# Relative attention: one pipeline step more between position scores and scores, and the DMA queue issues each write ahead of the previous tile's reads

**Trace summary.** One profiled execution on the slowest core, in us unless ns is written; L12 is line 12 of the kernel. 1 busy time (PEld: TensorE's weight loads), 2 busy tenths in 40 slices (PEclk: granted clock), 3 DMA queues, 4 the chain that ended last, 5 costly groups with the idle time before them and its releaser, 6 DMA issues.

```text
span 2219.2 us, 65325 instructions
## 1 busy us (share of the span) xinstructions
PE 1705.9 (77%) x21901; PEld 1448.3 (65%) x21965; DVE 1486.1 (67%) x3807; ACT 1306.5 (59%) x4126; POOL 1490.4 (67%) x2112
## 2 busy tenths in 40 slices
PE   4888888899998667787877799998400089999990
PEld 3777777688886545565555588886300089999990
DVE  3666666588886976666666588886700057777776
ACT  3777777466665866666666477775221156666660
POOL 7999999477775766677666466665378845555550
PEclk9999999899998989999999799997555589999995
DMA  9500000000000005555555100000011111111118
GB/s 302 98 2 2 2 2 4 11 18 18 18 17 6 1 30 172 160 169 170 170 162 166 42 19 19 19 18 1 1 49 52 51 45 50 49 50 50 50 46 232
DMA packets 116212, 141.15 MB, mean 64 GB/s; under 512 B 14449, under 2 KB 90802, under 8 KB 115634
## 3 DMA queue, kind: packets, MB, share of 16 engines
q1 hardware_dynamic: 107442, 119.39, 19.0%
q0 software_dynamic: 8448, 17.58, 2.4%
HBM read 72.39 MB, written 64.54 MB: 62 GB/s over the span
## 4 chain that ended last, share of the span: by engine, by line
PE 47%; POOL 23%; DMA 12%; DVE 9%; issue 5%; ACT 2%; SPq 1%; POOLq 0%; DVEq 0%; ACTq 0%
POOL root L542 11%; PE bank L1097 11%; PE bank L1250 7%; PE bank L1236 6%; DMA arena<-pos_dram 6%; POOL sorted_rows L570 6%; PE bank L1105 5%; DMA pos_dram<-arena 5%; PE bank L1193 4%; PE bank L1152 3%; DVE arena L996 3%; POOL rstd L516 2%; PE bank L1134 2%; PE bank L1198 2%; PE bank L1268 2%
## 5 line engine op out<-in xcount | busy, mean ns | idle before, releaser
L694 ACT ACTIVATE arena<-bank 128x512 f32<-128x512 f32 x384 | 230.5, 600 | 205.4 <-PE bank L1236 205.3
L1250 PE MATMUL bank<-v,arena 128*64 128x64 f32 x8192 | 301.4, 228 | 0.0
L1250 PEld LDWEIGHTS bank<-v,arena 128*64 128x64 f32 x8192 | 265.7, 140 | 40.0 <-issue 31.8
L1097 PE MATMUL bank<-xn,arena 128*128 128x128 f32 x2176 | 268.2, 277 | 1.0 <-ACT arena L744 1.0
L1236 PE MATMUL bank<-w_sb,arena 128*128 128x128 f32 x1536 | 247.3, 284 | 24.1 <-POOL arena L536 18.7
L542 POOL TENSOR_TENSOR root<-ss,half 128x20 f32<-128x20 f32 x64 | 262.3, 4098 | 0.0
L1097 PEld LDWEIGHTS bank<-xn,arena 128*128 128x128 f32 x2176 | 256.6, 194 | 1.2 <-issue 1.2
L1236 PEld LDWEIGHTS bank<-w_sb,arena 128*128 128x128 f32 x1536 | 167.6, 143 | 100.0 <-POOL arena L536 46.2
L664 ACT COPY v<-bank 64x64 f32<-64x64 f32 x1024 | 216.1, 211 | 20.0
L562 POOL TENSOR_TENSOR held<-half 128x1 f32<-128x1 f32 x200 | 89.6, 448 | 187.1 <-DVE o_sb L888 136.6
L536 POOL TENSOR_TENSOR arena<-arena,mx 128x1024 f32<-128x1024 f32 x64 | 121.8, 1902 | 127.9 <-DVE mx L1001 127.9
(11 more groups left out here) (175 smaller groups left out, 4549.0 us busy)
## 6 DMA issues: line engine op xcount, KB each, us to landing
pos_dram<-arena SPq DMA_DIRECT2D x64, 512.0 KB, 4.1
arena<-pos_dram SPq DMA_DIRECT2D x128, 256.0 KB, 3.8
sorted_rows<-arena SPq DMA_DIRECT2D x4, 2244.0 KB, 24.9
arena<-sorted_rows SPq DMA_DIRECT2D x136, 66.0 KB, 1.8
ctx_sb<-in_ctx_in SPq DMA_DIRECT2D x128, 64.0 KB, 1.8
arena<-y_tok SPq DMA_DIRECT2D x32, 256.0 KB, 4.2
w_sb<-in_w SPq DMA_DIRECT2D x3, 2048.0 KB, 14.7
out<-x_sb SPq DMA_DIRECT2D x16, 256.0 KB, 3.5
```

Of the source, the lines that this page charges most:

```text
L694: act.activation(pT[:, k % 2, half * HALF:(half + 1) * HALF], bank[:, 7, :], ACT.Exp, scale=SCALE).then_inc(s["pT_out"], 1)
L1097: mm = pe.matmul(bank[:, 1 + 2 * (k % 2) + n, c * P:(c + 1) * P], w_now[:, k % 2, n, c * P:(c + 1) * P], rows_T[:, k, :], start=True, stop ...
L1250: mm = pe.matmul(half_rows(pv_ps, b)[:, g * PVW:g * PVW + PVN], pT[:, k % 2, g * P + b * S:g * P + (b + 1) * S], v2[:, k, b * PVB + g * PV ...
```

**Old kernel.**

- time, median of 3 runs: 2219.23 us (2218.72 to 2220.18)
- the profiled execution: 2221.22 us, its span 2219.2 us
- busy share of the span: TensorE 77%, GpSimd 67%, VectorE 67%, ScalarE 59%
- write to `pos_dram`, issue to landing: 4.1 us (median), 64 of them
- read back to `shift_sb`, issue to landing: 3.8 us (median), 128 of them
- chain that ended last: reads from `pos_dram` 6%, writes to it 5%, the addition (L996) 3%

**Reference program.**

```python
def _relative_shift(x):
    b, h, s, _ = x.shape
    x = jnp.pad(x, ((0, 0), (0, 0), (0, 0), (1, 0)))
    x = x.reshape(b, h, s + 1, s)
    return x[:, :, 1:, :].reshape(b, h, s, s)
...
content_score = jnp.einsum('bhsp,bhtp->bhst', q + u, k)
pos_score = jnp.einsum('bhsp,htp->bhst', q + v, pos)
pos_score = _relative_shift(pos_score)
score = (content_score + pos_score) / jnp.sqrt(jnp.float32(P))
weights = jax.nn.softmax(score, axis=-1)
out = jnp.einsum('bhst,bhtp->bhsp', weights, val)
```

**Modification.** The lag of everything from the values on grows by one in sublayer "d", so that scores come three iterations behind position scores instead of two. SyncE's step for a tile is split: `pos_write` keeps the lag 4, and `pos_back`, with lag 5, issues the reads. In each iteration the write of tile t+1 stands ahead of the reads of tile t. The waits in the two parts are those of before, and no buffer is added.

```diff
-        "d": Sublayer("d", SHIFT_SIGNALS + POS_SIGNALS, dict(ln=0, xn=1, f1=2, qk=3, pos=4, v=5, kbd=5, s=6, pt=7, pv=8, o=9, out=10, resid=10), 2 * tiles, bias=True, before="c"),
+        "d": Sublayer("d", SHIFT_SIGNALS + POS_SIGNALS, dict(ln=0, xn=1, f1=2, qk=3, pos=4, back=5, v=6, kbd=6, s=7, pt=8, pv=9, o=10, out=11, resid=11), 2 * tiles, bias=True, before="c"),
...
-                    def pos_trip(t, k, q):
-                        T = t + u.base
+                    def pos_write(t, k, q):
                         sp.wait_ge(u.sem["pos_out"], t + 1)
                         at_least(sp, pos_ld[k], 32 * q)
                         rows = pos_dram[k].rearrange("(r n) -> r n", n=ROW)
                         sp.dma_start(rows[:, H:ROW], pos_sb[:, k % 2, :]).then_inc(pos_st[k], 16)
+
+                    def pos_back(t, k, q):
                         at_least(sp, u.sem["biased_scores"], t - 1)
                         sp.wait_ge(pos_st[k], 16 * q + 16)
                         for b in range(SEQ):
                             base = b * S * ROW + HK
                             back = pos_dram[k][base:base + S * HK].rearrange("(r n) -> r n", n=HK)
                             sp.dma_start(shift_sb[b * S:(b + 1) * S, k % 2, :], back).then_inc(pos_ld[k], 16)
-                    pipeline(sp, [(pos_trip, u.lags["pos"])], tiles)
+                    pipeline(sp, [(pos_write, u.lags["pos"]), (pos_back, u.lags["back"])], tiles)
```

**Estimate beforehand.** A memory round trip was taken to bound relative attention; without the write's landing, 5.45 us a tile was expected, as other bounds meet the loop. 63 x 0.7 = 44 us, less some 2, gave 42 us and 2177 us (2153 to 2205).

**After the run.** New time over old: 0.966, so faster.

The changed kernel takes 2144.24 us (median; 2142.72 to 2145.96) beside 2219.7 us of the kernel before: a ratio of 0.966, 95% interval 0.9643 to 0.9677, or 75.5 us less. The profiled execution took 2145.96 us, its span is 2144.0 us.

The account below looks back on a forecast made before the run.

Parts of the forecast that it names:

- the pace before: Relative-attention stage, kernel before: 6.15 us a tile on average, from the starts of the writes of 64 tiles, 834.9 to 1222.2 us.
- the pace after: Relative-attention stage, changed kernel: 5.45 us a tile expected, above a loop of two tiles at 5.3 and engine bounds of 5.0.
- the deeper pipeline: Cost of the added iteration, taken off the 44 us gain in relative attention: some 2 us.
- chain of waits: Relative attention before: reads, addition, position scores, eviction, write landing, next reads' start, 12.67 us for two tiles with gaps.
- slower outcome: Relative attention: reads queue behind the whole write, 6.5 us a tile, about 2231 us with one more iteration; slower given 0.04.
- its own sum: Gain in relative attention: 63 x 0.7 = 44 us, less some 2 us, so 42 us and 2177 us.
- a guess between bounds: Relative attention: TensorE busy 5.0 us a tile; addition, maximum and subtraction 5.0 us plus handovers; 5.45 us expected.
- The contention term: Relative attention's DMA queue: reads issued behind the next tile's write take an estimated 1.7 us more.
- the forecast loop: Relative attention, loop of two tiles after the change: 12.67 - 4.13 + 1.7 + 0.3 = 10.5 us, 5.3 a tile.
- The way to the other side: Relative attention's DMA queue: reads queue behind the whole write, loop again 12.67 + 0.3 us, about 2231 us; slower given 0.04.

**Why the prediction was wrong.**

The prediction was 2177 us (2153 to 2205); 2144.24 us was measured. The direction held, and so did the reason for it: the write's landing left the loop that set the pace. The sizes of the pace before and of the pace after were off, and both made the gain too small.

**The main cause.** Before, each write's landing stood in a loop of two tiles: reads land, addition, position scores of the tile two ahead, eviction, write lands, next reads are issued; 12.6 us for two tiles. The change puts one more iteration between position scores and scores, and lets the reads wait behind the next write's issue, by which time their own write has landed. The steps between reads fell from 6.36 to 5.13 us a tile, 77.6 us in 63 steps, of which 75.5 reached the end. From the last read to the end of the execution it is 995.4 us instead of 992.6, about the 2 us that were forecast for the deeper pipeline. With the reads taken out altogether after the second tile, the changed kernel took 2143.37 us beside 2144.24 us: nothing of the reads or of the waits for them is left on the path.

**Neither part does it alone.** The prediction treated the change as one. With the deeper lag alone the kernel took 2215.75 us beside 2217.82 (ratio 0.9981 to 1.0003): the loop through the addition was open, but write, landing and reads in sequence filled 6.4 us of the queue's time, since each write, issued right behind reads, then needed 5.0 us to land. With the queue's order alone it took 2423.55 us: the reads of a tile then wait for the next tile's write, whose position scores wait for the addition just before, a loop of one tile with 9.5 us in it.

**The pace before (a step that failed).** The prediction took 6.15 us a tile from the first and last start in a row of writes, 387.3 us over 63 steps, although its chain of waits gave 6.33 (12.67 / 2; the rows of that chain, from addition to addition, add up to 12.59). The row counted 62 writes, because it began at 830 us, behind the first two; 62 writes are 61 steps, 6.35 us. All 64 writes run from 823.1 to 1222.2 us, 6.33 us a tile, and the reads give 6.36. That made the gain 63 x 0.21 = 13 us too small. For its slower outcome, 2231 us, the prediction counted from 6.33; for its gain, from 6.15. With 6.33 in both, its own sum would have given 2166 us, still 22 us above the measured time.

**The pace after (the step that cost most).** The prediction said 5.45 us a tile, a guess between bounds of TensorE (5.0) and of addition, maximum and subtraction (5.0 and handovers). Measured: 5.13, another 63 x 0.32 = 20 us. 44 + 13 + 20 = 77 us, the difference by the reads. TensorE's 5.0 us came from a stretch with a granted clock of 0.98; after the change, at 1.00, its work is 0.944 x 5.13 = 4.84 us a tile. The pace of 5.13 is that of a loop of one tile: addition 1.91, handover 0.17, position scores (L1225) to the end of the weighing (L1251) 2.25, handover 0.1, residual (L1030) and heads 0.70, then the next addition at 1012.39 us. The changed kernel:

```profile
1007.25 1.90 DVE L997 TENSOR_TENSOR arena<-bank,arena 128x1024 f32<-128x1024 f32 x1
1007.34 0.66 PE L1237 MATMUL bank<-w_sb,arena 128*128 128x128 f32 x4 [0.28 <-POOL arena L537]
...
1009.33 0.69 PE L1225 MATMUL bank<-arena 32*64 32x256 f32 x16
...
1010.42 1.15 PE L1251 MATMUL bank<-v,arena 128*64 128x64 f32 x32
...
1011.69 0.29 DVE L1030 TENSOR_TENSOR x_sb<-x_sb,bank 128x128 f32<-128x128 f32 x1 [0.86 <-PE bank L1251]
```

With the addition, from the third tile on, made over half of the heads only, about 0.9 us shorter, the kernel took 2122.54 us, 4.83 us a tile, with TensorE busy 99% of the stage. With the row maximum 0.53 us shorter it took 2142.32 us, so the path through maximum and subtraction isn't the limit alone. That path (addition, maximum, subtraction, TensorE from the probability transposes to the end of the weighing, residual, heads) makes a loop of two tiles of 10.27 us, also 5.13 a tile, and TensorE does wait for the subtraction (L537) in the lines above. Whether it held the pace as well stays open: no run shortened the loop of one tile without shortening this one too.

The trace of the kernel before had nearly this number. VectorE there:

```profile
1001.32 1.93 DVE L996 TENSOR_TENSOR arena<-bank,arena 128x1024 f32<-128x1024 f32 x1 [0.65 <-DMA arena<-pos_dram]
...
1008.24 1.88 DVE L996 TENSOR_TENSOR arena<-bank,arena 128x1024 f32<-128x1024 f32 x1 [1.71 <-DMA arena<-pos_dram]
...
1013.91 1.92 DVE L996 TENSOR_TENSOR arena<-bank,arena 128x1024 f32<-128x1024 f32 x1 [0.49 <-DMA arena<-pos_dram]
```

From one addition to the next are 6.92 us, of which 1.71 are the wait that the change removes: 5.21 us are left. The next interval gives 5.67 - 0.49 = 5.18. Over all 63 intervals of the stage the median of this difference is 5.21 us and the mean 5.27.

**The contention term.** It was estimated at 1.7 us more for the reads; their median landing went from 3.8 to 4.2 us. This had no effect on the time, since another loop had taken over. But it made the forecast loop, 10.5 us for two tiles or 5.3 a tile, look close: with 0.4 in its place it is 12.67 - 4.13 + 0.4 + 0.3 = 9.2 us, 4.6 a tile. By the page "DMA: Bandwidth & Descriptors" of the Trainium skill, section "Queues, rings and completion order", descriptors are consumed in ring order on each DMA engine. The write's landing agrees: 3.0 us ahead of the reads, 5.0 us right behind them. The same page, section "Two DMAs through the same engine are not ordered", says that a dependent transfer has to wait for the first one's completion semaphore. The changed kernel keeps that wait for a tile's own write, one iteration later, when it is long past (3.0 us to landing in a step of 5.13). No run here left that wait out.

**The way to the other side.** The prediction named reads that queue behind the whole write, 6.5 us a tile and 2231 us. It didn't come: the reads, with a 512 KB write ahead of them, landed in 4.2 us.

**What to carry to other kernels.**

When a wait is taken out of a software pipeline, read the next limit from the trace of before: take the interval between two runs of the instruction that waited, less its wait, over many tiles. Here that gave 5.21 us (median) for a measured 5.13. It holds only if the change really removes the wait: with the deeper lag alone the wait stayed, at 6.38 us a tile. When a pace is worked out from a row, divide by that row's own steps, and look whether its window covers the stage: a row of 62 writes has 61 steps, whatever the number of tiles.

This round trip through memory needed both distance in tiles and a queue that doesn't stop at a landing. Draw every loop with its number of tiles before splitting such a change: here one part alone gave nothing and the other cost 206 us (2423.55 - 2217.82), the two together saved 75.

**What the hardware showed that I had not expected.**

- The landing of the same 512 KB write depends on its place in the queue (medians): 4.1 us in the kernel before, 5.0 us right behind the reads, 3.0 us ahead of them, and 2.6 us with the reads left out. Reads behind a write paid only 0.4 us.
- TensorE's work closed up almost fully: 0.94 busy at 5.13 us a tile, 0.995 at 4.83. The page "Perfetto Trace Analysis" of the Trainium skill, section "Identifying the Most-Contended Engine", warns against matmul busy share as a measure of distance to the limit. Here the measurement differs: the share did give how far this stage could still close up: 0.944 x 5.13 is 4.84 us, and 4.83 was measured with the shorter addition.
- In the kernel before, the granted clock was 0.83 in the windows from 900, 940 and 980 us, of 10 us each, and 1.00 in the seven others up to 1000 us; in the changed kernel, with TensorE busier (0.94 instead of 0.81), it was 1.00 from 900 to 1100 us.
- With the queue's order alone the granted clock in the stage was 0.80 in the mean, at TensorE busy 134.78 of 200 us. TensorE had been idle for 3.50 us, up to 1006.52 us, waiting for VectorE's addition; behind that the clock was 0.70 from 1006.5 to 1007.5 us and 0.50, the level of 1.2 GHz, from there to 1008.5 us. The 16 position-score matmuls took 0.91 us there and 0.62 us in the changed kernel, whose clock was 1.00:

```profile
900.00:1100.00 200.00, 134.78 (x1739) 96.91 (x1739) 86.65 (x146) 87.96 (x248) 92.80 (x105) 0.80 0.37 112
```
